# Adding the mask's bias to attention scores on VectorE in PSUM instead of by a TensorE product

## What was changed

The ones matrix, its product and their signals are dropped. The mask's bias is loaded to all 128 partitions, not to the first alone. VectorE adds it to the scores of a half in PSUM, in place, in one operation over both banks, ahead of the maximum.

```diff
-            e.dma_start(self.mb[p][0:1, :], self.mask_dram[bass.ds(i, 1), :]).then_inc(self.mb_l.sem, 16)
+            e.dma_start(self.mb[p][:, :], self.mask_dram[bass.ds(i, 1), :].to_broadcast([P, SEQS * T])).then_inc(self.mb_l.sem, 16)
...
-            e.wait_ge(self.s_ps.sem, self.s_ps.at(i - 1, 1))
+            e.wait_ge(self.sm_r.sem, self.sm_r.at(i - 1, 1))
             load_mask(i, p)
...
-                e.wait_ge(self.mb_l.sem, self.mb_l.at(i))
-            for cc in range(2):
-                e.matmul(PB[2 * half + cc][:, 0:T], self.onesb[:, :], self.mb[p][:, b * T:(b + 1) * T], start=True, stop=False)
             for cc in range(2):
                 c = 2 * half + cc
                 ins = e.matmul(PB[c][:, 0:T], self.qx[p][:, b, 4 * c:4 * c + 4, :].rearrange("p h s -> p (h s)"), self.cT[b % 2][:, :],
-                               start=False, stop=True)
+                               start=True, stop=True)
             ins.then_inc(self.s_ps.sem, 1)
...
-            e.copy(self.onesb[:, :], self.net.const("ones")).then_inc(self.ones_r.sem, 1)
...
-                e.memset(self.vlt[k][:, :], 0.0)
-                ins = e.memset(self.mb[k][:, :], 0.0)
+                ins = e.memset(self.vlt[k][:, :], 0.0)
...
+        def masked(i, u, p):
+            b = u // 2
+            e.wait_ge(self.s_ps.sem, self.s_ps.at(i, u + 1))
+            if u == 0:
+                e.wait_ge(self.mb_l.sem, self.mb_l.at(i))
+            s = n.PS[:, 2 * (u % 2):2 * (u % 2) + 2, 0:T]
+            mask = self.mb[p][:, b * T:(b + 1) * T].rearrange("p (o k) -> p o k", o=1).to_broadcast([P, 2, T])
+            e.tensor_tensor(s, s, mask, ALU.add).then_inc(self.sm_r.sem, 1)
+
         def negmax(i, u):
-            e.wait_ge(self.s_ps.sem, self.s_ps.at(i, u + 1))
+            e.wait_ge(self.sm_r.sem, self.sm_r.at(i, u + 1))
...
                 if ahead:
+                    masked(*ahead, p if u < 6 else 1 - p)
                     negmax(*ahead)
```

More of the change, by code:

```diff
@@ L3397, in plan @@
         self.mb = [self.sb(f"mb{k}", [P, SEQS * T], BF16) for k in range(2)]
-        self.onesb = self.sb("onesb", [P, P], BF16)
         self.nm = self.sb("negmax", [P, 8, 2])
@@ L3405, in plan @@
         self.zero_r = self.sig("paddings_ready", 1, 1)
-        self.ones_r = self.sig("scaled_bias_ready", 1, 1)
         self.bo_r = self.sig("output_bias_ready", 1, 1)
@@ L3423, in plan @@
         self.s_ps = self.sig("scores_in_psum", 8)
+        self.sm_r = self.sig("masked_scores_ready", 8)
         self.nm_r = self.sig("exponents_ready", 8)
@@ L3639, in tensor @@
         e.wait_ge(self.zero_r.sem, self.zero_r.at(0))
-        e.wait_ge(self.ones_r.sem, self.ones_r.at(0))
         context_T(0, 0, 0, 0, True)
@@ L3824, in vector @@
         for u in range(2):
+            masked(0, u, 0)
             negmax(0, u)
```

## The computation

```python
def _L2_xattn_ref(x, context, mask, Wq, Wk, Wv, Wo, bo):
    HEADS = 16
    DIM_HEAD = 64
    h, d = (HEADS, DIM_HEAD)
    scale = d ** (-0.5)
    b, n, _ = x.shape
    m = context.shape[1]
    q = (x @ Wq).reshape(b, n, h, d)
    k = (context @ Wk).reshape(b, m, h, d)
    v = (context @ Wv).reshape(b, m, h, d)
    sim = jnp.einsum('bihd,bjhd->bhij', q, k) * scale
    neg = -jnp.finfo(sim.dtype).max
    sim = jnp.where(mask[:, None, None, :], sim, neg)
    attn = jax.nn.softmax(sim, axis=-1)
    out = jnp.einsum('bhij,bjhd->bihd', attn, v)
    out = out.reshape(b, n, h * d)
    return out @ Wo + bo
```

## Where the time went without the edit

| | |
|---|---|
| median of 3 runs | 4362.77 us |
| profiled execution | 4353.66 us |
| span of the profile | 4351.9 us |
| third cross-attention, its scores | 2012 to 2996 us of the span |
| busy between 2012 and 3010 us (998 us) | PE 920, VectorE 423, ScalarE 699, GpSimd 899 us |
| TensorE clock granted there | 1.00 |

### Profiler output for the unedited kernel

One profiled execution on the slowest core, in us unless ns is written; L12 is line 12 of the kernel. 1 busy time (PEld: TensorE's weight loads), 2 busy tenths in 40 slices (PEclk: granted clock), 3 DMA queues, 4 the chain that ended last, 5 costly groups with the idle time before them and its releaser, 6 DMA issues.

```text
span 4351.9 us, 82567 instructions
## 1 busy us (share of the span) xinstructions
PE 3689.1 (85%) x25218; PEld 2711.3 (62%) x25218; DVE 2602.5 (60%) x5931; ACT 2459.5 (57%) x6227; POOL 2493.0 (57%) x1869
## 2 busy tenths in 40 slices
PE   6777799999777677888999999997579996887998
PEld 3444466666566566886676767675456675654665
DVE  5666566666686876854434444444956664665655
ACT  6777566666565465635767676766434443443222
POOL 5999999999920000007999999993099996000000
PEclk9999799999899999989999999999789997888999
DMA  5555211211100000001111110111000000000000
GB/s 181 177 182 176 78 60 55 63 61 52 56 7 3 0 16 12 1 40 39 38 37 35 37 42 30 42 31 56 0 17 23 14 22 9 30 0 1 1 0 20
DMA packets 120992, 189.95 MB, mean 44 GB/s; under 512 B 10448, under 2 KB 89168, under 8 KB 119968
## 3 DMA queue, kind: packets, MB, share of 16 engines
q1 hardware_dynamic: 111584, 137.84, 9.6%
q0 software_dynamic: 9280, 50.53, 3.6%
HBM read 133.48 MB, written 54.85 MB: 43 GB/s over the span
## 4 chain that ended last, share of the span: by engine, by line
PE 54%; DVE 15%; POOL 11%; ACT 10%; issue 8%; DVEq 1%; ACTq 0%; DMA 0%; POOLq 0%; SPq 0%
PE banks L3588 4%; PE banks L3580 3%; POOL memory L2775 3%; POOL memory_t L2763 3%; PE banks L3606 3%; PE banks L3534 3%; PE banks L1664 2%; PE banks L3569 2%; ACT L_xattn_e L3698 2%; PE banks L1402 2%; PE banks L1665 2%; POOL memory_t L2773 2%; PE banks L3052 2%; PE banks L3039 2%; PE banks L3016 2%
## 5 line engine op out<-in xcount | busy, mean ns | idle before, releaser
L2763 POOL TENSOR_TENSOR memory_t<-memory,memory_scan 128x1024 f32<-128x1024 f32 x257 | 607.2, 2363 | 954.2 <-DVE stats L383 937.2
L2775 POOL TENSOR_TENSOR memory<-memory,memory_t 128x1024 f32<-128x1024 f32 x257 | 606.6, 2360 | 20.2
L2773 POOL TENSOR_TENSOR memory_t<-memory_mk,memory_scan 128x1024 f32<-128x1024 f32 x257 | 506.8, 1972 | 20.2
L1402 PEld LDWEIGHTS banks<-w,L_ffn_hidden 128*128 128x128 f32 x2816 | 348.0, 195 | 82.7 <-issue 81.8
L1402 PE MATMUL banks<-w,L_ffn_hidden 128*128 128x128 f32 x2816 | 350.4, 278 | 0.1
L2765 POOL TENSOR_TENSOR memory_t<-memory_t 128x512 f32<-128x512 f32 x257 | 330.2, 1285 | 20.2
L1391 DVE SCALAR_TENSOR_TENSOR L_ffn_acc<-banks,L_ffn_expertweights,L_ffn_acc 128x128 f32<-128x128 f32 x672 | 189.0, 344 | 201.5 <-PE banks L1402 199.8
L3176 ACT ACTIVATE L_xattn_e<-banks,L_xattn_negmax 128x257 f32<-128x257 f32 x512 | 238.6, 473 | 111.7 <-DVE L_xattn_negmax L3271 108.0
L3771 DVE TENSOR_TENSOR L_xattn_lx<-L_xattn_e,consts 128x16 f32<-128x16 f32 x128 | 103.7, 810 | 326.4 <-ACT L_xattn_e L3698 326.4
L1496 ACT ACTIVATE L_ffn_hidden<-banks,w 128x512 f32<-128x512 f32 x224 | 153.2, 687 | 217.2 <-PE banks L1529 210.3
L3569 PE MATMUL banks<-L_xattn_cT,w 128*128 128x257 f32 x1024 | 264.9, 381 | 0.0
(11 more groups left out here) (554 smaller groups left out, 9562.7 us busy)
## 6 DMA issues: line engine op xcount, KB each, us to landing
scan_inputs<-memory_og SPq DMA_DIRECT2D x64, 768.0 KB, 3.6
memory_scan<-scan_inputs POOLq DMA_DIRECT2D x64, 768.0 KB, 4.5
L_xattn_cx<-in_context SPq DMA_DIRECT2D x256, 128.0 KB, 2.1
memory_rows<-in_context SPq DMA_DIRECT2D x65, 256.0 KB, 3.7
L_xattn_mb<-mask_bias SPq DMA_DIRECT2D x32, 257.0 KB
w<-in_w_L_xattn SPq DMA_DIRECT2D x1, 4160.0 KB, 12.2
w<-in_w_L_ffn SPq DMA_DIRECT2D x1, 3669.0 KB, 11.7
w<-in_w_L_ffn SPq DMA_DIRECT2D x1, 3076.0 KB, 10.2
```

Of the source, the lines that this page charges most:

```text
L1402: ins = e.matmul(self.net.PB[4 + x % 2][:, j * P:(j + 1) * P], self.h[:, (2 * x + k) % 4, j * P:(j + 1) * P], w[:, a:a + P], start=(k == 0 ...
L2763: e.tensor_tensor(self.t1[:], self.M[:], ka, ALU.mult).then_inc(c.sem, 1)
L2773: e.tensor_tensor(self.t1[:], self.mk[:].rearrange("p i (h o) -> p i h o", o=1).to_broadcast(full), ku, ALU.mult).then_inc(c.sem, 1)
L2775: ins = e.tensor_tensor(self.M[:], self.M[:], self.t1[:], ALU.add)
```

## Timing with the edit

The kernel now needs 2.0% more time.

The changed kernel took 4448.95 us, the median of 4 runs (4446.55 to 4450.8), against 4363.7 us for the kernel before (4 runs). The ratio is 1.0197, with a 95% interval of 1.0179 to 1.0215: the change costs 85 us. The forecast was 4398 us, in a range of 4345 to 4440 us: the direction was right, the size was not.

The account below looks back on a forecast made before the run. TensorE, 92% busy, shares the pace with ScalarE, which waits for VectorE's reciprocals. Addition 2.1 us less products 1.0 us gives 1.1 us for each of 32 tiles, 35 us slower: 4398 us, range 4345 to 4440 us.

Parts of the forecast that it names:

- Where the work would land: Third cross-attention: after each odd half the addition goes wholly into the path ScalarE, VectorE, ScalarE, TensorE; four times a tile.
- The price of the addition: Third cross-attention: 0.70 us per VectorE addition, hidden once a tile by the output projection, exposed three times: 2.1 us a tile.
- The scan: GpSimd's scan runs beside the third cross-attention with spare time before its results are needed; no cost was put on it.
- The worth of the products: Of TensorE's 56 us for 256 removed pairs, four or five pairs a tile lie on the path: 1.0 us saved.
- The slack: Rival: 53 waits in 256 show slack at most crossings, products return most of 56 us; about 4325 us; chance faster 0.18.
- The mask's load: The broadcast load of the mask is asked for a tile ahead and should not show.

## Review

### Why the prediction was wrong

The measured time is 4448.95 us, 85 us over the 4363.7 us of the kernel before; 35 us were forecast.

**Main cause.** The addition stands in VectorE's fixed order between the end of one normalisation on ScalarE and the reciprocals that release the next, and in front of it on the same path stands a small VectorE operation, the spreading of the last probabilities (128x16 elements), that is held up by GpSimd's scan: 175 ns undisturbed, up to 2395 ns beside the scan. The kernel before hid most of that stall in slack of ScalarE; the addition used the slack up, and both became visible. Three numbers show it. With the addition kept, but the reciprocals taken ahead of it and of the maximum, the kernel took 4351.47 us, 0.9976 of the kernel before (0.9962 to 0.9991). With the scan moved out of this attention, the change cost 0.50 us a tile (30.66 against 30.16 us) in place of 2.98 us (33.54 against 30.56 us). With the spreading cut to one column, which isn't held up, the changed kernel took 4371.31 us, 78 us less (74 us by the ratios to the kernel before on each occasion), while the same cut is worth 10 us in the kernel before. A second operation that is held up in the same way, the normalisation of the next tile's rows, adds to it: with it cut to one column as well, the changed kernel took 4349.81 us.

**Where the work would land.** The forecast said that the addition goes into the path ScalarE, VectorE, ScalarE, TensorE after each odd half. That was right: 110 of ScalarE's 118 waits for reciprocals in the changed kernel fall there, the wait rose from 17.2 to 142.7 us, TensorE's wait for ScalarE from 45.4 to 121.6 us, and taking the addition and the maximum off that path gave all of the loss back. It missed that TensorE would also wait for VectorE directly, 44.3 us in all for three of its results, 3.3 us at most before.

**The price of the addition, the step that failed first.** The forecast had 0.7 us three times a tile, 2.1 us. The 0.7 us of one operation was right (688 ns), but the addition costs 33.54 - 30.45 = 3.09 us a tile against the kernel with neither product nor addition. The sum took the operation's own length and asked only whether the path had slack, and not what else on the path was waiting to become visible. The spreading was in the trace of before: 103.7 us for 128 operations on 16 elements a partition, 810 ns in the mean, 176 ns at the least and 1572 ns at the most. No term of the sum held it. The scan was mentioned only as running "beside all this" with time to spare, and what it does to VectorE was left out.

**The worth of the products, a second term that failed.** The forecast credited 1.0 us a tile, four or five pairs of products of the 256 that the change removes. With the products taken out and nothing added, the tile was 0.11 us shorter and the kernel took 4354.18 us, 0.9982 of the kernel before (0.9966 to 0.9998). TensorE, 92% busy, still had to wait: for ScalarE 72.0 us in place of 45.4 us, and for the held-up spreading 12.6 us in place of 0.8 us at most. The errors of the two terms are of nearly one size, 1.0 and 0.9 us a tile, and go the same way: 1.1 us a tile were forecast, 3.09 - 0.11 = 2.98 us were measured. Without the scan the whole change cost 0.50 us a tile, less than the 1.1 us; so it is the stall that made the forecast too low. How the two terms divide without the scan wasn't run.

**The slack.** In the kernel before ScalarE waited for reciprocals at 53 of 256 normalisations, and the forecast took this as a way in which the change could end faster. Slack there was, but the stall already used it: with the scan moved away ScalarE waits once there, 0.2 us in all.

**The mask's load.** It was forecast not to show, and doesn't: the kernel without the addition keeps it and is no slower than the kernel before.

**Open.** Why the mean stall rose from 810 to 1132 ns in the changed kernel, but was 811 ns with the reciprocals ahead of the addition, isn't shown. It is 41.2 us in 128 operations, and not the whole loss: with the spreading done as a copy of the same size, which is held up too, the change lengthened it by 21.5 us and still cost 66.8 us (4433.01 against 4366.17 us). How much the maximum, which moved with the addition, had in the gain of that order isn't shown either.

### What to carry to other kernels

Before adding an operation to an in-order engine, list all that stands between the wait that starts its path and the signal that ends it, and look at the spread of each duration, not at the sum of them: an operation of one size whose longest is nine times its shortest (1572 and 176 ns here, before the change) is probably being held up, and the slack that hides it is not free to spend. Where an addition has to be made, try to put it behind the signal that another engine waits for; here this took the whole loss away. And an engine that is 92% busy isn't thereby the one that sets the pace: taking 6% of TensorE's work in this attention away (56 of 920 us) made a tile 0.4% shorter (30.56 to 30.45 us).

### What the runs showed of the hardware

- A VectorE operation on as few as 16 elements a partition in SBUF is held up until the GpSimd operation beside it ends: 174 to 2502 ns for a copy of 16 elements from one source, 175 to 179 ns for the product of that size with the scan moved away. Copies of one column (142 to 156 ns in every run) and reciprocals of two (145 to 169 ns) were never held up beside the same scan, nor were the maximum, the addition and the head copy, which read PSUM.
- The Trainium skill, "SBUF — State Buffer", section "Who interferes with whom", says that a copy or a tensor_scalar can contend with GpSimd too, where its operands allow one of the two-port modes. The trace agrees for the copy of 128x16 (up to 2502 ns) and for the rows' normalisation, up to 2.2 us in the changed kernel and 342 to 349 ns without the scan. Which mode they ran in, no run shows.
- A held-up operation shows as a long duration, not as idle time before it, so the list of waits doesn't name GpSimd at all; the coincidence of the two ends (2430.85 and 2430.82 us) does.
- In the changed kernel TensorE stops longer, and its granted clock falls for short stretches; between 2012 and 3000 us it stood at 1.00 in the kernel before, and at 1.00 in the changed kernel without the scan. The windows of the changed kernel (from:to, length, busy us of PE, PEld, DVE, ACT, POOL with counts, PEclk, DMA share, GB/s):

```profile
2441.00:2446.00 5.00, 4.41 (x15) 2.84 (x16) 1.03 (x4) 2.21 (x8) 4.22 (x3) 0.66 0.49 157
2446.00:2454.00 8.00, 7.31 (x58) 6.70 (x58) 2.65 (x7) 5.16 (x15) 7.59 (x6) 1.00 0.00 0
```

  A mean of 0.66 in 5 us is part of the time at the lower of the two levels, 1.2 GHz, and the rest at 2.4 GHz; TensorE had stood idle 1.34 us before its work at 2441.59 us. Over the whole attention the mean was 0.99, and the two groups that grew, the head products (248.4 us in all, 241.0 us before) and the transposes (164.8 us, 160.3 us before), grew by 12 us together. As an estimate, a mean of 0.99 over 1088 us is 11 us, so the falls can account for about an eighth of the 92 us, and they come with the stops.
